# An attention kernel in fp32 pieces: the values of image 0 by way of GpSimd, four normalisations in halves

**Profile.** The page is one execution under the profiler, slowest core; times in us unless marked ns, Lnnn a source line. Parts: engine busy times, 40 slices in busy tenths (PEclk is TensorE's granted clock), DMA queues, the critical chain, the costliest instruction groups (busy, mean ns, idle before and its releaser), DMA issues.

```text
span 172.8 us, 2602 instructions
## 1 busy us (share of the span) xinstructions
PE 161.3 (93%) x967; PEld 134.2 (78%) x967; DVE 126.2 (73%) x217; ACT 95.1 (55%) x178; POOL 64.9 (38%) x73
## 2 busy tenths in 40 slices
PE   7789893986999999999999999999999999998994
PEld 6667682765888898787888898787898888886893
DVE  1316698779698897567898887567899889899512
ACT  3024554576765572567766573567766566667410
POOL 1006016526622257226624256216625252834020
PEclk9999999999999999999999999999999999999999
DMA  4703000020000001000000101000000101000111
GB/s 138 197 0 121 4 0 0 14 109 0 4 2 0 0 4 61 0 0 0 4 0 0 61 4 63 0 0 0 4 0 4 61 0 65 0 0 0 61 61 64
DMA packets 2829, 4.76 MB, mean 28 GB/s; under 512 B 448, under 2 KB 1280, under 8 KB 2816
## 3 DMA queue, kind: packets, MB, share of 16 engines
q1 hardware_dynamic: 2304, 4.39, 7.2%
q10 hardware_dynamic: 512, 0.20, 0.7%
HBM read 2.49 MB, written 2.10 MB: 27 GB/s over the span
## 4 chain that ended last, share of the span: by engine, by line
PE 83%; DVE 8%; DMA 3%; POOL 2%; ACT 2%; issue 1%; SPq 0%; ACTq 0%
PE numer L336 22%; PE turned L317 15%; PE ring L222 8%; PE ring L224 8%; PE ring L223 8%; DVE negmax L667 3%; PE aux L281 3%; DMA X<-x_dram 3%; PE aux L228 3%; PE aux L343 2%; PE aux L234 2%; PE aux L222 2%; PE aux L223 1%; PE aux L224 1%; DVE P L675 1%; PE ring L383 1%
## 5 line engine op out<-in xcount | busy, mean ns | idle before, releaser
L811 POOL TENSOR_SCALAR shift<-negmax,rho 128x1 f32<-128x1 f32 x32 | 27.9, 871 | 82.7 <-DVE negmax L667 78.1
L667 DVE TENSOR_REDUCE negmax<-ring 128x1 f32<-128x1024 f32 x32 | 39.1, 1223 | 18.5 <-PE ring L224 18.1
L521 ACT ACTIVATE P<-ring,shift 128x1024 f32<-128x1024 f32 x32 | 35.8, 1119 | 9.8 <-POOL shift L811 9.6
L682 DVE TENSOR_TENSOR PT_lo<-turned,PT_hi 128x512 fp32r<-128x512 f32 x62 | 39.8, 681 | 0.9 <-ACT PT_hi L529 0.9
L529 ACT ACTIVATE PT_hi<-turned 128x512 fp32r<-128x512 f32 x62 | 33.7, 596 | 9.3 <-PE turned L317 9.3
L317 PE MATMUL turned<-identity,P 128*128 128x128 f32 x256 | 33.6, 274 | 0.6 <-DVE PT_lo L682 0.6
L317 PEld LDWEIGHTS turned<-identity,P 128*128 128x128 f32 x256 | 29.5, 141 | 4.0 <-DVE P L675 1.0
L222 PE MATMUL ring<-Z_hi,t_hi 128*128 128x512 f32 x64 | 26.5, 414 | 0.6 <-DVE t_lo L712 0.6
L224 PE MATMUL ring<-Z_lo,t_hi 128*128 128x512 f32 x64 | 25.2, 394 | 0.0
L223 PE MATMUL ring<-Z_hi,t_lo 128*128 128x512 f32 x64 | 25.1, 393 | 0.0
L675 DVE TENSOR_SCALAR P<-P,rden 128x1024 f32<-128x1024 f32 x32 | 24.1, 754 | 1.1
(11 more groups left out here) (116 smaller groups left out, 198.0 us busy)
## 6 DMA issues: line engine op xcount, KB each, us to landing
out_dram<-result SPq DMA_DIRECT2D x7, 256.0 KB, 2.0
X<-x_dram SPq DMA_DIRECT2D x3, 512.0 KB, 3.3
X<-x_dram SPq DMA_DIRECT2D x2, 256.0 KB, 4.4
out_dram<-result SPq DMA_DIRECT2D x1, 192.0 KB, 1.9
w<-weights_dram SPq DMA_DIRECT2D x1, 128.0 KB, 5.8
wi<-inner_dram ACTq DMA_DIRECT2D x1, 64.2 KB, 5.6
pg_w<-pg_weights_dram ACTq DMA_DIRECT2D x1, 64.0 KB, 3.6
pg_b<-pg_bias_dram ACTq DMA_DIRECT2D x1, 64.0 KB, 5.6
```

The lines of the kernel that those rows point to most:

```text
L521: nc.scalar.activation(P[:, n % P_BUFFERS, :], ring[:, n % 2, :], ACT.Exp, bias=shift[:, t:t + 1], accum_out=den[:, t:t + 1]).then_inc(pro ...
L667: nc.vector.tensor_reduce(negmax[:, t:t + 1], ring[:, n % 2, :], AX.X, ALU.max, negate=True).then_inc(max_ready, 1)
L682: nc.vector.tensor_tensor(PT_lo[:, group % GROUPS, half_chunks(half), rows], turned[:, columns(half)].rearrange("p (j r) -> p j r", j=CHUN ...
L811: nc.gpsimd.tensor_scalar(shift[:, t:t + 1], negmax[:, t:t + 1], rho[:, b % 2, t:t + 1], rho[:, b % 2, t:t + 1], ALU.subtract, ALU.add).th ...
```

**Old kernel.**

| | us |
|---|---|
| median of 3 runs | 175.65 (175.43 to 176.45) |
| profiled execution, its own time | 174.63 |
| its span in the trace | 172.8 |
| PE busy | 161.3 (93%), 967 matmuls |
| DVE busy | 126.2 (73%) |
| ACT busy | 95.1 (55%) |
| POOL busy | 64.9 (38%) |
| granted TensorE clock | 1.00 of full speed |

**Reference program.**

```python
# block 1, per image: x_flat is [128, N], N = 1024; g, theta, phi are [64, N]
g_x, theta_x = conv1x1(x_flat, g_w, g_b).T, conv1x1(x_flat, theta_w, theta_b).T
phi_x = conv1x1(x_flat, phi_w, phi_b)
y = matmul(matmul(theta_x, phi_x) / N, g_x).T        # [N, N] times [N, 64]
x = x_flat + conv1x1(y, out_w, out_b)
# block 2
theta, phi = conv1x1(x, theta_w, theta_b), conv1x1(x, phi_w, phi_b)   # 128 channels
scores = einsum("ncp,ncq->npq", theta, phi) / sqrt(128)
attn = softmax(scores, axis=-1)
f = einsum("npq,ncq->ncp", attn, x)
out = x + conv1x1(f, conv1_w, conv1_b)
```

**Modification.** The values of image 0 are copied whole to V_plain (the tile that was V_last) by ScalarE, which also writes their row terms rho; GpSimd then writes V_hi and V_lo from V_plain. All three parts go by way of numer, and (0, "V2") leaves the order of aux. In the lead-in TensorE computes the second part of t before the first values, and the last half of t after the second scores. X of image 1 is split on GpSimd ahead of the first row shifts, and Z of image 1 one step earlier. For tiles 1 to 4 VectorE multiplies columns 0 to 511 of P by the reciprocal of the row sum and ScalarE columns 512 to 1023. The last steps of the kernel use V_plain in place of V_last. Declarations and that renaming are left out of the diff.

```diff
@@ -30,6 +30,8 @@
+SHARED = 4
 WARM_UP = 28
@@ -52,10 +54,10 @@
 JOBS = ("pg0", "pg1", "MT", "R", "A", "Z0", "Z1", "t0", "V0", "V1", "V2", "t1")
-AUX_ORDER = ([(0, "MT"), (0, "R"), (0, "A"), (1, "pg0"), (0, "t1"), (0, "V2")] + [(1, job) for job in JOBS[2:]]
+AUX_ORDER = ([(0, "MT"), (0, "R"), (0, "A"), (1, "pg0"), (0, "t1")] + [(1, job) for job in JOBS[2:]]
              + [(b, job) for b in range(2, IMAGES) for job in JOBS])
-SPLIT_ORDER = [(b, job) for b, job in AUX_ORDER if job in ("t0", "V0", "V1", "V2", "t1") or (job == "A" and b)]
+SPLIT_ORDER = [(b, job) for b, job in AUX_ORDER if job in ("t0", "t1") or (b and job in ("A", "V0", "V1", "V2"))]
@@ -311,6 +314,8 @@
                     pe.wait_ge(probs_normed, n + 1)
+                elif 1 <= n <= SHARED:
+                    pe.wait_ge(second_normed, n)
                 if n >= 1:
@@ -323,8 +328,9 @@
                         if b == 0:
-                            pe.wait_ge(first_v_lo, 2)
-                        pe.wait_ge(aux_free, aux_after(b, "V2"))
+                            pe.wait_ge(first_v_lo, len(V_PARTS))
+                        else:
+                            pe.wait_ge(aux_free, aux_after(b, "V2"))
                     if group >= 1:
@@ -389,19 +395,19 @@
             scores(0)
+            queries(0, first_t_bank(1), FIRST_T[1]).then_inc(first_t, 1)
             pe.wait_ge(first_z_ready, 1)
...
             value_chunks(0, numer, 0).then_inc(first_v, 1)
-            queries(0, first_t_bank(1), FIRST_T[1]).then_inc(first_t, 1)
+            scores(1)
             job_t(0, 1)
-            scores(1)
...
-            def first_value_part():
-                pe.wait_ge(first_z_ready, 2)
-                pe.wait_ge(first_v_lo, 1)
-                value_chunks(0, numer, 1).then_inc(first_v, 1)
...
+            def first_value_part(part):
+                pe.wait_ge(first_z_ready, HALVES)
+                pe.wait_ge(first_v_copied, part)
+                value_chunks(0, numer, part).then_inc(first_v, 1)
@@ -420,8 +426,8 @@
             def late_job(b, t):
-                if t == 0 and b == 1:
-                    job_V(0, 2)
+                if t == 1 and b == 1:
+                    first_value_part(2)
                 if t == 0 and b > 1:
@@ -442,7 +448,7 @@
                 if n == 0:
-                    first_value_part()
+                    first_value_part(1)
                 if n >= GT:
@@ -520,6 +526,12 @@
+            def norm_second(n):
+                t = n % TILES
+                act.wait_ge(rden_ready, n + 1)
+                nc.scalar.activation(P[:, n % P_BUFFERS, columns(1)], P[:, n % P_BUFFERS, columns(1)], ACT.Copy,
+                                     scale=rden[:, t:t + 1]).then_inc(second_normed, 1)
@@ -557,15 +569,26 @@
-            def first_v_high(part):
-                act.wait_ge(first_rho, part + 1)
-                high_values(0, numer, part, first_v_hi)
+            def first_row_terms(part):
+                act.wait_ge(first_v, part + 1)
+                first, last = V_PARTS[part]
+                nc.scalar.activation(rho[:, 0, first:last].rearrange("p (j c) -> p j c", c=1),
+                                     chunks_of(numer, part)[:, :, C:C + 1], ACT.Identity,
+                                     bias=r0).then_inc(first_rho, 1)
...
+            def first_values(part):
+                if part:
+                    first_row_terms(part)
+                first, last = V_PARTS[part]
+                nc.scalar.activation(V_plain[:, first * C:last * C].rearrange("p (j c) -> p j c", c=C),
+                                     chunks_of(numer, part)[:, :, 0:C], ACT.Copy).then_inc(first_v_copied, 1)
...
             first_t_high(1)
+            first_row_terms(0)
             exps(0)
-            first_v_high(0)
+            first_values(0)
             high_t(0, 1)
@@ -584,10 +607,10 @@
             def late_job(b, t):
-                if t == 0 and b == 1:
-                    high_V(0, 2)
                 if t == 1:
                     copy_R(b)
+                if t == 1 and b == 1:
+                    first_values(2)
                 if t == 2:
@@ -606,9 +629,11 @@
                 if n == 0:
-                    first_v_high(1)
+                    first_values(1)
                 if n + 2 < ALL:
                     exps(n + 2)
+                if n + 1 <= SHARED:
+                    norm_second(n + 1)
             copy_numer(ALL_GROUPS - 2)
@@ -672,7 +697,8 @@
                 dve.wait_ge(rden_ready, n + 1)
-                nc.vector.tensor_scalar(P[:, n % P_BUFFERS, :], P[:, n % P_BUFFERS, :],
+                cols = columns(0) if 1 <= n <= SHARED else slice(0, PIX)
+                nc.vector.tensor_scalar(P[:, n % P_BUFFERS, cols], P[:, n % P_BUFFERS, cols],
                                         rden[:, t:t + 1], None, ALU.mult).then_inc(probs_normed, 1)
@@ -713,14 +739,6 @@
-            def first_v_low(part):
-                dve.wait_ge(first_v_hi, part + 1)
-                low_values(0, numer, part, first_v_lo)
...
-            def first_row_terms(part):
-                dve.wait_ge(first_v, part + 1)
-                row_terms(0, numer, part).then_inc(first_rho, 1)
@@ -729,13 +747,9 @@
             row_max(0)
-            dve.wait_ge(u_copied, 1)
-            first_row_terms(0)
             first_t_low(1)
...
             row_max(1)
-            first_v_low(0)
-            low_t(0, 1)
@@ -750,8 +764,6 @@
             def late_job(b, t):
-                if t == 0 and b == 1:
-                    low_V(0, 2)
                 if t == 0 and b > 1:
@@ -765,15 +777,13 @@
                     row_max(n + 2)
+                if n == 0:
+                    low_t(0, 1)
                 norm(n + 1)
...
                 low_turned(n, 0)
-                if n == 0:
-                    first_row_terms(1)
                 low_turned(n, 1)
-                if n == 0:
-                    first_v_low(1)
             dve.wait_ge(turned_ready, ALL * HALVES)
@@ -784,6 +794,17 @@
         def _(pool):
+            def high_x(b):
+                pool.wait_ge(x_loaded[b], 16)
+                if b >= 2:
+                    pool.wait_ge(aux_free, aux_after(b - 1, "Z1"))
+                nc.gpsimd.tensor_copy(X_hi[:, :], X[:, b % 2, :]).then_inc(x_hi, 1)
...
+            def low_x(b, half):
+                pool.wait_ge(x_hi, b)
+                nc.gpsimd.tensor_tensor(X_lo[:, columns(half)], X[:, b % 2, columns(half)],
+                                        X_hi[:, columns(half)].bitcast(F32), ALU.subtract).then_inc(x_lo, 1)
@@ -794,33 +815,24 @@
             nc.gpsimd.tensor_tensor(UT_lo[:, :], U[:, 0:C], UT_hi[:, :].bitcast(F32), ALU.subtract).then_inc(u_lo, 1)
+            high_x(1)
             for half in range(HALVES):
...
                                         Z_lo[:, 0, columns(half)].bitcast(F32), ALU.add).then_inc(first_z_ready, 1)
+            low_x(1, 0)
...
                 if t in (0, 3, 6):
-                    if b == 0 and t < 6:
+                    if b == 0:
                         pool.wait_ge(first_rho, t // 3 + 1)
...
-            def high_x(b):
-                pool.wait_ge(x_loaded[b], 16)
-                if b >= 2:
-                    pool.wait_ge(aux_free, aux_after(b - 1, "Z1"))
-                nc.gpsimd.tensor_copy(X_hi[:, :], X[:, b % 2, :]).then_inc(x_hi, 1)
...
-            def low_x(b, half):
-                pool.wait_ge(x_hi, b)
-                nc.gpsimd.tensor_tensor(X_lo[:, columns(half)], X[:, b % 2, columns(half)],
-                                        X_hi[:, columns(half)].bitcast(F32), ALU.subtract).then_inc(x_lo, 1)
@@ -838,7 +850,18 @@
+            def split_first_values(part):
+                first, last = V_PARTS[part]
+                cols = slice(first * C, last * C)
+                pool.wait_ge(first_v_copied, part + 1)
+                nc.gpsimd.tensor_copy(V_hi[:, 0, cols], V_plain[:, cols]).then_inc(first_v_hi, 1)
+                pool.wait_ge(first_v_hi, part + 1)
+                nc.gpsimd.tensor_tensor(V_lo[:, 0, cols], V_plain[:, cols], V_hi[:, 0, cols].bitcast(F32),
+                                        ALU.subtract).then_inc(first_v_lo, 1)
...
             row_shift(0)
+            low_x(1, 1)
+            split_first_values(0)
             row_shift(1)
@@ -847,18 +870,20 @@
                 if i + 1 < IMAGES:
-                    if t == 0:
+                    if t == 0 and i:
                         high_x(i + 1)
                         low_x(i + 1, 0)
-                    if t == 1:
+                    if t == 1 and i:
                         low_x(i + 1, 1)
-                    if t == 3:
+                    if n in (0, 2):
+                        split_first_values(1 if n == 0 else 2)
+                    if t == (3 if i else 2):
                         split_z(i + 1, 0)
-                    if t == 4:
+                    if t == (4 if i else 3):
                         split_z(i + 1, 1)
...
```

(11 more changed lines are left out.)

**Effect.** Run time went down by 2.8%.

| | us |
|---|---|
| before, in the comparison | 176.05 (175.43 to 176.75) |
| after | 170.98 (170.90 to 171.47) |
| ratio | 0.9717, 95% interval 0.967 to 0.9763 |
| profiled execution after, its own time | 171.47 |
| its span | 169.6 |

The gain is 5.07 us by the medians. By the spans of the two traces it is only 172.8 - 169.6 = 3.2 us. Where the other 1.9 us lie is the second half of this study. Ratios leave out executions that took over 1.5% longer than the shortest of the same kernel, while medians take all, so a ratio need not be that of the medians beside it.

The account below looks back on a forecast made before the run. TensorE was taken as the bound mid-run, with 5.6 us of waits in image 0; carrying the engines' order forward left about 2.0 us at the turn of tile 4, so 175.65 - 2.0 = 173.6 us, range 172.3 to 174.9.

Parts of the forecast that it names:

- the price of that wait: Image 0, TensorE ahead of MT of image 1: the 2.9 us wait for aux to be freed falls away.
- the carrying forward of the engines' order: Image 0: turns of tiles 1 to 4 come about 2.4, 1.3, 1.0 and 2.0 us earlier; TensorE then keeps the lead.
- MT follows the fourth scores at once: Image 0: with the last value part sent to numer, MT of image 1 can start right after scores(3).
- The wait of t for the split of Z: Ahead of image 1's first t: 1.4 us fall away, as GpSimd splits Z before its 0.91 us shift.
- The halves: ScalarE, image 0: four half normalisations of about 0.6 us; R is copied after one, delaying A, Z and tile 2's turn.
- The size of a half: On ScalarE a half normalisation should take about 0.6 us, estimated from 1.11 us for 1024 columns.
- The way to a slower kernel: ScalarE limits image 0, exponentials delayed four times 0.6 us less 1.4; about 176.7 us; chance of slower 0.04.
- the reordering of t: Image 0, ahead of the second scores: t before the values saves most of TensorE's 0.6 us wait.

**Why the prediction was too small.**

The direction was right, the size was not: 5.07 us were gained where 2.0 were forecast, and the 170.98 us lie below the range of 172.3 to 174.9.

**The main cause.** In the kernel before TensorE stood still for 2.9 us ahead of MT of image 1 (the product of phi and g that opens the work on that image), because MT shares the bank aux with the last value part of image 0 and waited until VectorE had copied it out. In most executions half the clock followed on that idle stretch. With that part sent by way of the bank numer alone, and all else as before, the kernel took 172.33 us against 175.52. With the whole way of the values changed alone it took 171.43 us, which is 4.4 of the 5.1 us.

**The step that failed first: the price of that wait.** The prediction counted the wait as its own length and put the clock at nothing, as the trace of before showed 1.00 throughout. A second trace of before shows the clock at half from about 30.6 to 34.0 us, beginning 1 us after that wait has ended; the turn of tile 1 there took 1.97 us, where it takes 1.09 at full clock, and from the first scores on the work took 1.5 us longer. By their mean clock 32 of 36 timed executions of before had such a fall (7 of them had 0.98 and not 0.99, so more of it; none of these has a trace). With useless matmuls put into the idle stretch, and MT starting no earlier, nine of ten executions kept 2.4 GHz and the median fell from 175.52 to 174.05 us. Executions of before at full clock took 174.0 us, and the median of all 36 is 175.7. So about 1.7 us of the 5.1 are the clock, and this term was missing from the sum. One number of before pointed at it: the profiled execution took 174.63 us and each timed one 175.43 or more, so the trace was not of the execution whose median was forecast.

**The step that failed second: the carrying forward of the engines' order.** The prediction had the turns of tiles 1 to 4 come 2.4, 1.3, 1.0 and 2.0 us earlier; they came 2.87, 2.25, 1.94 and 3.57 us earlier (0.23 us of an earlier load taken off). Three of its terms are mis-sized, by some 0.5 us each. The turn of tile 1 came 0.5 us earlier than said. Between the turns of tiles 1 and 2 the prediction gave back 1.1 us of the lead, where 0.6 were given back. And at the turn of tile 4, by the earlier split of Z, it gained 1.0 us, where 1.6 were gained. What made the count come out so stays open. A likely source, which no run shows, is that it added whole durations of ScalarE: the instructions overlap at their ends in the trace (the copy of the values at 25.89 for 0.51 us, the exponential of tile 2 already at 26.26). Beside before at full clock the gain is 174.0 - 170.98 = 3.0 us where 2.0 were forecast.

**What held.** MT follows the fourth scores at once, at 26.59 us, as said. From then on TensorE waits only 0.7 us more in image 0, and the lead is kept but for 0.3 us. The wait of t for the split of Z went. With the split put back behind the shifts the kernel took 171.65 us, so its place is worth 0.67 us by the medians and 0.4 by the traces; TensorE then waited 0.46 us for it and not 1.4, so most of that wait had gone by what came ahead of it.

**What was half right.** The halves were put down as a cost to ScalarE that holds up R, and with it A and the turn of tile 2. With them undone the kernel took 170.56 us, so they cost some 0.4 us. They do hold up the turn of tile 2, by 0.45 us, but the relief of VectorE makes up for it: Z of image 1 starts at 33.39 us with them and at 33.62 without. The cost that stays comes from ScalarE's copy of Z behind the half of tile 3, where TensorE waits 0.40 us, and from the turn of tile 4, which waits for its half and takes 1.37 us where others take 1.03. The size of a half was right: it kept ScalarE from its next instruction for 0.61 to 0.62 us, against 0.6 estimated, though its row in the trace is 0.73 us long on average. The way to a slower kernel, with ScalarE as the limit in image 0, did not come: the halves cost 0.4 us in all, not 2.4.

**What the reordering of t did not do.** It was to save most of the 0.6 us ahead of the second scores; the wait is 0.7 us in after. The second scores start earlier (19.50 against 20.41 us), since the last half of t moved behind them, but the total of TensorE's work up to the third scores is the same.

The gain by parts, from the medians: clock 1.7 (175.7 to 174.0), the wait of MT 1.7 (174.0 to 172.33), the rest of the values' way 0.9 (172.33 to 171.43), the rest 0.45 (171.43 to 170.98). Together they are 4.75; the other 0.3 us of the 5.07 are that the four executions of before in the comparison took 176.05 us and all 36 later ones 175.7. The parts come from different batches and are good to some 0.3 us each: by the traces, counted from the first scores, they are 1.5, 2.0, 0.5 and 0.4. In the last part are 0.67 for the place of Z's split, -0.42 for the halves, and by difference 0.2 for t and X, which were not tried alone and are within the spread of the runs.

**What to carry to other kernels.**

A wait of TensorE can cost more than its length: when an idle stretch goes, look at the granted clock behind it, and in more than one execution, since one trace can be the exception. If the profiled execution is shorter than every timed one, ask which execution the sum describes. A job that waits in a shared bank's order behind a copy by a busy engine is worth moving to another bank; here that alone brought 3.2 of the 5.1 us. And work handed to a second engine should not stand ahead of that engine's copies that others wait for.

**What was not expected of the hardware.**

An idle stretch of 2.9 us led to half the clock in one trace of before and left it full in the other; by their mean clock 32 of 36 timed executions had the fall and 4 had not. Standing still for 1.02 and 0.81 us with 1.07 us of small matmuls between them left it at 1.00 in nine of ten.

VectorE's half normalisation took 0.49 us for tile 1 and 1.30 us for tile 4, both in after, both 512 columns. The timeline of VectorE:

```profile
25.23 0.49 DVE L701 TENSOR_SCALAR P<-P,rden 128x512 f32<-128x512 f32 x1
...
37.11 1.30 DVE L701 TENSOR_SCALAR P<-P,rden 128x512 f32<-128x512 f32 x1
```

GpSimd was free during the first and subtracted Z_hi from Z, 36.85 to 38.13 us, during the second. In the kernel with the split of Z put back, where that subtraction runs from 38.33 us on and GpSimd has a row shift beside the half of tile 4, the same half takes 0.49 us:

```profile
37.04 0.49 DVE L701 TENSOR_SCALAR P<-P,rden 128x512 f32<-128x512 f32 x1
```

So the 0.8 us come with GpSimd's subtraction. The Trainium skill, page "GPSIMD Engine Reference", section "1. Specifications", lists GpSimd's interfaces to SBUF as shared with VectorE, with contention for some forms of VectorE's instructions; the three rows agree with that.
